# A decoder layer on one core: another order of the attention stages on every engine

### What is the reference?

```python
# 32 sequences of 128 rows of 256; 16 heads of 16
h = layernorm(x) * ln_w + ln_b
q, k, v = split(h @ qkv_w.T + qkv_b); q, k = unit length per head
x1 = layernorm(x + (x + softmax(q @ k.T * 4) @ v @ out_w.T + out_b))
Q = x1 @ Wq.T; K = ctx @ Wk.T; V = ctx @ Wv.T
x2 = layernorm(x1 + softmax(Q @ K.T / 4 + causal and pad mask) @ V @ Wo.T)
# then a mixture of 8 experts (top 2) and a shared one, and a last layernorm
```

### Which lines change?

Five tuples get another order: those of SyncE (sp), GpSimd (pool), ScalarE (act), VectorE (dve) and TensorE (pe). A stage that crosses the end of the tuple has its number raised or lowered by one, so that it is done for the same sequence a pass later or earlier. The stages themselves are the same.

```diff
@@ -550,8 +550,8 @@
                         sp.wait_ge(max_stored, 16)
                         sp.dma_start(all_max[:, :, :], max_dram.partition_broadcast(P)).then_inc(max_loaded, 16)
 
-            ORDER = (("piece0", 0), ("piece1", 0), ("x2", 4), ("piece2", 0), ("piece3", 0), ("context", 2), ("x", 0),
-                     ("piece4", 0), ("weights1", 0), ("piece5", 0), ("weights0", 0), ("piece6", 0))
+            ORDER = (("piece0", 0), ("weights1", 1), ("piece1", 0), ("weights0", 0), ("piece2", 0), ("x2", 4), ("piece3", 0),
+                     ("piece4", 0), ("context", 2), ("piece5", 0), ("x", 0), ("piece6", 0))
             in_order(sp, ORDER, stage_of, PEEL)
             for s in range(2):
                 sp.wait_ge(x2_stored[s], 16 * PAIRS)
@@ -739,8 +739,8 @@
                 elif what == "cross out":
                     rstd(mv3[s], rstd3[s], rstd3_ready, mv3_ready, r)
 
-            ORDER = (("cross out", 4), ("self norms", 1), ("self out", 2), ("self twice", 0), ("self rstd", -1),
-                     ("cross x1", 3))
+            ORDER = (("self rstd", 0), ("cross out", 4), ("self norms", 1), ("self out", 2), ("self twice", 0),
+                     ("cross x1", 2))
             in_order(pool, ORDER, stage_of, PEEL)
 
 
@@ -914,10 +914,10 @@
                 else:
                     weights_stage(what, i, s)
 
-            ORDER = (("cross o_T", 4), ("self sums", 2), ("cross q", 3), ("weights1", 0), ("weights0", 0), ("cross x2_T", 4),
+            ORDER = (("self units_T", 2), ("cross sums", 4), ("weights0", 0), ("cross v", 3), ("self exp1", 2),
+                     ("cross o_T", 4), ("self exp0", 2), ("self sums", 2), ("cross q", 3), ("weights1", 0), ("cross x2_T", 4),
                      ("self o_T", 2), ("cross exp1", 3), ("cross exp0", 3), ("cross probs1", 3), ("self x1_T", 2),
-                     ("cross probs0", 3), ("self units_T", 1), ("cross sums", 3), ("self rows_T", 0), ("cross v", 2),
-                     ("self exp1", 1), ("self exp0", 1))
+                     ("self rows_T", 0), ("cross probs0", 3))
             in_order(act, ORDER, stage_of, PEEL)
 
             for k in range(2):
@@ -1199,12 +1199,12 @@
                 else:
                     piece_stage(what, i, s)
 
-            ORDER = (("piece0", 0), ("cross out", 4), ("self sums_T", 2), ("piece1", 0), ("cross norm", 4),
-                     ("cross scores1", 3), ("cross scores0", 3), ("piece2", 0), ("cross gate", 4), ("self v", 1),
-                     ("self out", 2), ("piece3", 0), ("self units", 1), ("self norm", 2), ("self xhat", 0),
-                     ("cross probs1", 3), ("self units_T", 1), ("piece4", 0), ("cross probs0", 3), ("cross k", 2),
-                     ("weights1", 0), ("piece5", 0), ("self row", -1), ("cross sums_T", 3), ("weights0", 0), ("piece6", 0),
-                     ("self qk", 0), ("self squares", 0))
+            ORDER = (("self row", 0), ("weights1", 1), ("piece0", 0), ("cross sums_T", 4), ("self qk", 1), ("weights0", 0),
+                     ("piece1", 0), ("self squares", 1), ("piece2", 0), ("cross out", 4), ("self sums_T", 2),
+                     ("cross norm", 4), ("piece3", 0), ("self xhat", 0), ("cross scores1", 3), ("self v", 1),
+                     ("cross gate", 4), ("cross scores0", 3), ("piece4", 0), ("self out", 2), ("self units", 1),
+                     ("piece5", 0), ("self norm", 2), ("cross probs1", 3), ("self units_T", 1), ("cross k", 2), ("piece6", 0),
+                     ("cross probs0", 3))
             in_order(dve, ORDER, stage_of, PEEL)
 
 
@@ -1611,10 +1611,11 @@
                 else:
                     cross_stage(stage, i, s, r, again)
 
-            ORDER = (("cross o_T", 4), ("self sums", 2), ("cross out", 4), ("self sums_T", 2), ("cross scores", 3),
-                     ("cross x2_T", 4), ("self o_T", 2), ("self v", 1), ("cross gate", 4), ("self out", 2), ("cross kv", 2),
-                     ("cross probs1", 3), ("self units_T", 1), ("self x1_T", 2), ("cross probs0", 3), ("self rows_T", 0),
-                     ("cross sums", 3), ("self scores", 1), ("cross sums_T", 3), ("self qk", 0), ("cross q", 2))
+            ORDER = (("cross sums_T", 4), ("self scores", 2), ("cross o_T", 4), ("cross q", 3), ("self sums", 2),
+                     ("cross out", 4), ("self sums_T", 2), ("cross scores", 3), ("self o_T", 2), ("cross x2_T", 4),
+                     ("self v", 1), ("cross gate", 4), ("self out", 2), ("cross kv", 2), ("cross probs1", 3),
+                     ("self units_T", 1), ("self x1_T", 2), ("cross probs0", 3), ("self rows_T", 0), ("cross sums", 3),
+                     ("self qk", 0))
             in_order(pe, ORDER, stage_of, PEEL)
```

### What did one profiled run look like?

The page is one execution under the profiler, slowest core; times in us unless marked ns, Lnnn a source line. Parts: engine busy times, 40 slices in busy tenths (PEclk is TensorE's granted clock), DMA queues, the critical chain, the costliest instruction groups (busy, mean ns, idle before and its releaser), DMA issues.

```text
span 1406.1 us, 33088 instructions
## 1 busy us (share of the span) xinstructions
PE 1206.8 (86%) x11200; PEld 992.9 (71%) x11201; DVE 973.4 (69%) x2123; ACT 685.7 (49%) x1601; POOL 473.9 (34%) x440
## 2 busy tenths in 40 slices
PE   4687888999899999999677979999999999999760
PEld 2465667677677667667466868989998989897650
DVE  3889777787887878786485546666666666665766
ACT  1345566667666666666343334444444444443332
POOL 4324344444544445552035531112111111112222
PEclk9899999999999999999899999999999999999985
DMA  5566233443334443340578731111111111111346
GB/s 188 168 176 185 71 109 122 135 138 114 104 122 134 134 134 125 111 127 32 189 254 297 242 117 49 42 52 46 41 44 49 42 46 49 45 40 51 122 158 225
DMA packets 105219, 162.78 MB, mean 116 GB/s; under 512 B 10301, under 2 KB 84542, under 8 KB 104896
## 3 DMA queue, kind: packets, MB, share of 16 engines
q1 hardware_dynamic: 93984, 128.27, 29.5%
q10 hardware_dynamic: 4352, 16.78, 3.3%
q0 software_dynamic: 6816, 16.86, 3.3%
HBM read 102.47 MB, written 61.23 MB: 116 GB/s over the span
## 4 chain that ended last, share of the span: by engine, by line
PE 46%; issue 19%; POOL 10%; DVE 10%; DMA 7%; ACT 2%; POOLq 2%; DVEq 1%; SPq 1%; ACTq 0%
PE up_psum L1650 16%; PE down_psum L1657 16%; POOL qk_rn L719 5%; DMA w_piece<-W 4%; PE ps_self L1472 2%; PE ps_cross L1472 2%; POOL xs_dram L793 2%; PE ps_scores L1501 2%; PE xT_psum L1634 2%; PE ps_cross L1481 2%; PE ps_scores L1584 2%; DMA xs<-x_dram 2%; DVE piece_max L1160 1%; DMA xs_dram<-x_ring,row_of 1%; PE ps_self L1466 1%
## 5 line engine op out<-in xcount | busy, mean ns | idle before, releaser
L957 ACT ACTIVATE hid<-up_psum,b_now,unscale 128x256 f32<-128x256 f32 x440 | 224.7, 561 | 352.9 <-PE up_psum L1650 318.3
L1650 PE MATMUL up_psum<-xsT,w 128*128 128x256 f16 x1872 | 255.3, 273 | 0.0
L1657 PE MATMUL down_psum<-w,hid_parts 128*128 x1872 | 255.3, 273 | 0.0
L805 POOL DMA_INDIRECT y_dram<-ys,row_of x78 | 78.1, 1002 | 376.4 <-DVE ys L1400 366.2
L1657 PEld LDWEIGHTS down_psum<-w,hid_parts 128*128 128x128 f16 x1872 | 183.2, 98 | 21.2
L1650 PEld LDWEIGHTS up_psum<-xsT,w 128*128 x1872 | 183.2, 98 | 20.8
L1225 DVE TENSOR_SCALAR hid_parts<-hid,scale 128x512 f16<-128x512 f32 x220 | 108.9, 495 | 122.3 <-ACT hid L957 122.1
L719 POOL TENSOR_TENSOR qk_rn<-qk_ss,minus_half 128x32 f32<-128x32 f32 x32 | 175.7, 5490 | 14.1 <-DVE qk_ss L1077 14.1
L1227 DVE SCALAR_TENSOR_TENSOR hid_parts<-hid,scale,hid_parts 128x512 f16<-128x512 f32 x220 | 167.6, 762 | 16.6
L712 POOL TENSOR_TENSOR rstd<-mv,minus_half 128x1 f32<-128x1 f32 x96 | 57.7, 601 | 344.7 <-DVE mv L1025 344.5
L882 ACT ACTIVATE S<-ps_scores,minus_max 128x128 f32<-128x128 f32 x512 | 135.9, 422 | 2.4 <-DVE minus_max L1108 1.7
(11 more groups left out here) (191 smaller groups left out, 1994.5 us busy)
## 6 DMA issues: line engine op xcount, KB each, us to landing
w_piece<-W SPq DMA_DIRECT2D x36, 512.0 KB, 3.8
w_piece<-W SPq DMA_DIRECT2D x48, 384.0 KB, 3.8
w_parts<-w_split SPq DMA_DIRECT2D x48, 384.0 KB, 3.1
w<-w_parts ACTq DMA_DIRECT2D x16, 1024.0 KB, 6.4
xs_dram<-empty SPq DMA_DIRECT2D x12, 903.0 KB, 5.7
xs<-xs_dram SPq DMA_DIRECT2D x39, 258.0 KB, 2.7
y_in<-y_dram SPq DMA_DIRECT2D x16, 512.0 KB, 6.1
x_in<-x SPq DMA_DIRECT2D x32, 128.0 KB, 2.1
```

Of the source, the lines that this page charges most:

```text
L805: pool.indirect_dma_start(y_rows, bass.IndirectOffsetOnAxis(row_of[:, TILES * i + t:TILES * i + t + 1], 0), ys[par][:, t, :], None, bounds ...
L957: a = act.activation(hid[b % 2][:, at, :], up_psum[:, b, at * ROWS_OF:(at + 1) * ROWS_OF], ACT.Gelu, bias=b1_now[par][:, m:m + 1], scale=u ...
L1650: t = pe.matmul(up_psum[:, b, at:at + ROWS_OF], w1_of(e, a, c, m), xsT[par][:, x, c, :], start=(k == 0), stop=(k == len(products) - 1))
L1657: d = pe.matmul(down_psum[t][:, 0:DIM], hid_parts[par][:, h, m, t * P:(t + 1) * P], w2_of(e, a, m), start=(m == 0 and k == 0), stop=(m == ...
```

### How fast was the old version?

| | before |
|---|---|
| time, median of 3 | 1422.04 us |
| the profiled execution's own time | 1407.85 us |
| its span | 1406.1 us |
| TensorE busy (PE) | 1206.8 us, 86% |
| VectorE busy (DVE) | 973.4 us, 69% |
| ScalarE busy (ACT) | 685.7 us, 49% |
| GpSimd busy (POOL) | 473.9 us, 34% |
| 275 to 315 us of the span: PE, DVE, ACT, POOL busy of 40 us | 36.24, 32.28, 26.01, 19.66 us |

### What did the forecast say?

No engine saturated: a ring of waits bounds attention. Sequences go from 18.62 to about 21.1 us; 47 us over 12 pairs plus 8 elsewhere gives +55 on 1422, so 1477 us, 8 times in 10 between 1445 and 1502.

### What happened to the run time?

New time over old: 1.0245, so slower.

The changed kernel takes 1453.99 us (median of 4, 1453.18 to 1459.5) against 1420.65 us before (median of 4, 1415.81 to 1424.21): a ratio of 1.0245, with a 95% interval of 1.0204 to 1.0286, or 34.8 us on 1420.65. The traced execution after took 1459.5 us (span 1457.8), a little over its median; that of before took 1407.85 us, 13 under its own. So the two spans differ by 51.7 us, more than the kernels do, and what follows compares the pace of stages, not the spans.

The account below looks back on a forecast made before the run.

Parts of the forecast that it names:

- every engine to run its stages in the written order: In steady attention each engine executes its stages in a fixed order; they wait for one another in a ring, none saturated.
- hT ahead of PT: ScalarE copies hT (0.80 us) before its half of PT, so TensorE's cross sums wait longer: +0.8 to 1.0 us a sequence.
- The wait for E: TensorE before the self sums: E copies with o2T's between, about 2.8 us against 1.3 of work, +1.5 us a sequence.
- What came back from the weights' load: Weight stages move apart in attention, so the 1.1 us by which every second sequence is longer was expected to go.
- The sum: Last 12 pairs: 24 x 2.5 - 12 x 1.1 = 47 us; first four pairs and ends 8; together +55 on 1422.
- its two terms: Attention sequences 2.5 us longer each, less 1.1 us regained in every second one.

### Why was the prediction right in direction and mechanism, and too high?

The main cause of the measured 1.0245 is that two copies of ScalarE come too late for TensorE in the new order. hT (which the qk projection reads) is copied ahead of ScalarE's half of PT (which the weighted sums of cross-attention, the cross sums, read at once). And the two copies of E (which the weighted sums of self-attention, the self sums, read), with the copy of o2T between them, have only the turn of o2 and the q projection to hide under, since the qk projection went ahead of the self scores. With the PT copy put back alone the kernel took 1.0177 of before, with the scores and the E copies put back alone 1.007, and with both 0.9972 (0.9943 to 1.0001): without these two no loss is left. Exchanging VectorE's half of the PT copy with its copy of the keys (k_diag) instead changed nothing (1.0253). This direction and these two places were what the prediction forecast.

*TensorE cannot do anything else in such a wait.* The prediction took every engine to run its stages in the written order. The trace bears it out: the product of w_o had its input o2T at 405.59 and started at 407.56, after the wait for E and the self sums. The Trainium skill, page "TensorE: Matmul & The Clock Gate", section "Step-by-step: what each phase is for", says that matmuls stay in program order and only weight loads are pulled ahead; the trace agrees, with that matmul 1.97 us behind its input.

*hT ahead of PT: forecast +0.8 to 1.0 us a sequence; it costs 0.76.* Put into the old order alone it made the sequence of 18.62 us one of 19.38. In the changed kernel, taking it out gives back 0.52 only, because VectorE's half of PT, now behind k_diag, is the next to be late: the cross sums then started 0.10 us after that half ended.

*The wait for E: forecast +1.5; the time from the cross sums to the self sums grew by 1.34 (5.51 to 6.85),* 1.07 of it the wait itself. The forecast allowed 2.8 us from the end of the scores to the self sums against 1.3 of work; the trace has the scores end 4.51 us and the self sums start 6.85 us after the cross sums, which is 2.34. The forecast added the copies' durations and about 0.45 for handing over. In the trace the three copies took 2.21 us from the first start (404.29) to the last end (406.50), as each starts a little before the one ahead of it has ended (the copy of o2T at 405.21, when the first E copy ends at 405.31), and handing over took 0.13.

*A gain that the forecast left out, and that came to nothing.* On TensorE the turn of o1 now goes ahead of the turn of x2 (the rows that attention hands on), which no longer waits 0.35 us for VectorE: over attention TensorE's wait for x2 fell from 19.8 to 3.5 us. The time from the cross scores to the next projection of v became 0.23 us shorter (1.99 to 1.76), and the time from there to the turn of the unit vectors 0.22 longer (5.20 to 5.42). Together they are 7.19 and 7.18, and the rows name the reason: that turn comes behind GpSimd's power for the lengths of q and k (qk_rn), which stands in GpSimd's order behind a stage that needs the w_o product. Its row before:

```profile
411.58 5.43 POOL L719 TENSOR_TENSOR qk_rn<-qk_ss,minus_half 128x32 f32<-128x32 f32 x1
```

and after:

```profile
410.81 5.43 POOL L719 TENSOR_TENSOR qk_rn<-qk_ss,minus_half 128x32 f32<-128x32 f32 x1
```

It starts 0.89 and 0.88 us after the cross scores (410.69 and 409.93), and the turn follows 0.87 us behind its end in both. The exchange of the two turns was not run alone. All in all the sequence became 2.10 us longer, 20.72 for 18.62; the prediction said 2.5. With the PT copy, the scores and the E copies put back it was 19.05 on average, so these two account for 1.67 of the 2.10 us; the other 0.43 stays and is covered by what follows.

*What came back from the weights' load: forecast 1.1 us a pair of sequences, it was 1.55.* Every second sequence was longer before, as ScalarE waited for a loaded piece of the weights with x2T, which TensorE wants, behind it. The rows of one such sequence before:

```profile
425.11 0.41 SPq L530 DMA_DIRECT2D xs_dram<-empty  x1
...
426.28 1.34 SPq L470 DMA_DIRECT2D w_piece<-W  x1
...
432.00 0.94 ACT L905 ACTIVATE w_split<-w_piece,scale 128x768 f16<-128x768 f32 x1 [3.22 <-DMA w_piece<-W]
...
433.26 0.61 PE L1472 MATMUL ps_cross<-w_gate,x2T 128*128 128x8 f32 x4 [0.93 <-ACT x2T L839]
```

SyncE issues a 903 KB clear of xs_dram ahead of this load in every second sequence, and from the load's issue to the split 5.72 us pass; in the sequence before it, without the clear, 3.85. That the clear makes the difference was not tested alone. In the changed kernel the load behind the clear is issued 14.8 us before its split (428.01 and 442.79). The forecast read 1.1 from a single pair. Over 22 sequences (from the seventh to the 29th cross sums) the old kernel took 426.65 us, 17.0 more than 22 times 18.62; one of the eleven long sequences took 22.54 us, and the others average 1.31 over the short ones. The new places of the weights' stages removed the wait and not just hid it: with the PT copy, the scores and the E copies put back and two sequences in 38.11 us, faster than before, ScalarE still never waited for a piece. With the weights' stages then moved back towards their old places it waited 5.0 us or more in every second sequence and about 2.6 in the others, and the kernel took 1.0486 of before.

*The sum.* For 22 sequences: 22 x 2.10 - 11 x 1.55 = 29.2 us, and the traces have 456.20 - 426.65 = 29.6. The prediction's way of counting gives 22 x 2.5 - 11 x 1.1 = 43 for the same stretch; it was 14 too high here, 9 from the length of the sequence and 5 from what the load gave back. For the other ten sequences and the ends its sum leaves 12 of its 55 us, and the traces have 12. Attention ended 41.7 us later in the traces of the kernels themselves and 36.6 us later with VectorE's exchange, at the same pace of 20.72; the medians differ by 34.8 by the ratio. The traced execution of the kernel before is 13 us under its median; where the median ones lose these was not traced and stays open. So the forecast of +55 us, to 1477, was about 20 too high: most of it by the sizes of its two terms, and 7 lie between the traces and the medians, which stays open.

### What carries over to other kernels?

Judge an order of stages by each consumer: what lies on its engine between the producer and it, against the length of the copies in between on the other engine, in that engine's order. A stage that is ready early is worth little to copy early if a copy that TensorE wants at once stands behind it. And price the other side with the same care: a wait that shows in every second pass only is averaged over many passes, not read from one. A shorter wait ahead of a stage that another engine's chain sets, like TensorE's for x2 here, need not give anything back.

### What did the runs show of the hardware that was not expected?

With the PT copy, the self scores and the E copies put back and the weights' stages moved towards their old places, ScalarE stood 5.03 us for a load. TensorE was busy for 4.10 of 7.00 us there, and its granted clock fell to 0.79 of full speed in that stretch and 0.75 in the next, in which it was busy for 6.79 of 7.80 us: part of it at the lower level of 1.2 GHz instead of 2.4. Behind the wait the product of w_out took 2.05 us and the projections of the context 1.91 and 1.81, against 1.11, 1.05 and 1.03 in the kernel before. The long wait so costs more than itself, which is a part of why the sequence became 24.5 us. The kernel before has this too: in two sequences ScalarE stood 4.65 and 4.70 us for a load, the clock granted over the sequence was 0.92, and they took 22.49 and 22.54 us where the other long ones took about 20. The changed kernel's waits of 1.07 and 1.38 us a sequence left it at 1.00.
